# First-layer routing by one-hot products instead of 256 scatters, experts fed by gathers issued four ahead

## The diff under test

In layer 0 the rows are no longer scattered. Each item's rows are stored once, by a plain DMA, to a table in token order (288 floats a row). What stands in each slot is worked out on chip: a slot number is split into its low 7 bits and the rest; for each tile of 128 tokens GpSimd makes the one-hot of the low bits (128 x 8 x 128, two passes), VectorE the one-hot of the high bits times the token's number (128 x 8 x 64, two passes), and TensorE sums their 8 products (128 x 128 by 128 x 64, bf16) into a list of slots; VectorE adds the four tiles' lists of an item up. An extra iteration at the end serves the last item, where VectorE makes two of the four low one-hots. Rows are emptied ahead only for what remains. In the experts, two indirect gathers per expert fetch its 256 rows from the table through the list, four experts ahead, into six row buffers; y and the transposed down weights have three buffers, h two; the loops are unrolled. TensorE's order is up, next expert's transposes, down; VectorE evacuates the next expert's transposes before it makes the hidden values. The scatters of layer 1 are spread in equal quarters over an iteration.

```diff
+
+            def store_rows(b):
+                sp.wait_ge(s["row_rdy"], b + 1)
+                sp.wait_ge(s["gate_rdy"], b + 1)
+                sp.dma_start(rows[rows_of(b), :].rearrange("(t p) w -> p t w", p=P), rowb[0][:, :, :]).then_inc(s["row_out"], 16)
...
-                if layer == 0 and it == -1:
-                    for at_ in range(SPARE, SLOTS, SPARE):
-                        sp.dma_start(rows[at_:at_ + SPARE, :], rows[0:SPARE, :]).then_inc(c.empty0, 16)
-                    for x in c.spares:
-                        sp.dma_start(x, rows[0:SPARE, 0:x.shape[1]]).then_inc(c.empty0, 16)
+                if layer == 0 and prev is not None:
+                    store_rows(prev)
+                if layer == 0 and 0 <= it < len(c.spares):
...
+                elif kind == "list":
+                    dve_made = b == B - 1 and t % 2
+                    pe.wait_ge(s["lo_dve" if dve_made else "lo_pool"], made(b, t))
+                    pe.wait_ge(s["hv_rdy"], 4 * b + t + 1)
+                    for k in range(8):
+                        done = pe.matmul(out[:, 0:N_HI], lo1[t % 2][:, k, :], hv[t % 2][:, k, :], start=k == 0, stop=k == 7)
...
 
+            def high(b, t):
+                spread = hi_f[:, t, :].unsqueeze(2).to_broadcast([P, 8, N_HI])
+                dve.wait_ge(s["idx_rdy"], b + 1)
+                wait(dve, full["list"], 4 * b + t - 1)
+                dve.tensor_tensor(hv[t % 2][:, :, :], c.lanes[:, 0:N_HI].unsqueeze(1).to_broadcast([P, 8, N_HI]), spread,
+                                  ALU.is_equal).then_inc(s["hchain"], 1)
+                dve.wait_ge(s["hchain"], 4 * b + t + 1)
+                dve.tensor_scalar(hv[t % 2][:, :, :], hv[t % 2][:, :, :], c.tok1[:, 0:1], None, ALU.mult).then_inc(s["hv_rdy"], 1)
+
+            def low_bits(b, t):
+                dve.tensor_tensor(lo1[t % 2][:, :, :], c.lanes[:, :].unsqueeze(1).to_broadcast([P, 8, P]),
+                                  lo_f[:, t, :].unsqueeze(2).to_broadcast([P, 8, P]), ALU.is_equal).then_inc(s["lo_dve"], 1)
+
+            def enlist(b, t):
+                got = bank_of("list", t)[:, 0:N_HI]
+                at = 4 * b + t
+                dve.wait_ge(full["list"], at + 1)
+                wait(dve, s["lchain"], at)
+                dve.tensor_scalar(part_[:, :], got, 0.0, float(P * at), ALU.is_gt, ALU.mult)
+                dve.tensor_tensor(listed[:, :], got, listed[:, :], ALU.add).then_inc(evac["list"], 1)
+                dve.wait_ge(evac["list"], at + 1)
...
+            if token is not None:
+                dve.wait_ge(s["lchain"], 4 * B)
+                dve.scalar_tensor_tensor(out=part_[:, :], in0=listed[:, :], scalar=0.0, in1=c.spare1[:, :],
+                                         op0=ALU.is_equal, op1=ALU.mult).then_inc(s["lchain"], 1)
+                dve.wait_ge(s["lchain"], 4 * B + 1)
+                dve.scalar_tensor_tensor(out=token[:, :], in0=listed[:, :], scalar=-1.0, in1=part_[:, :],
+                                         op0=ALU.add, op1=ALU.add).then_inc(s["lchain"], 1)
...
-            cut = [0, NSCAT // 8, NSCAT // 4, NSCAT // 2, NSCAT]
-            for it in range(-3, B + 2):
...
+            def low_bits(b, t):
+                pool.wait_ge(s["idx_rdy"], b + 1)
+                wait(pool, full["list"], 4 * b + t - 1)
+                wait(pool, s["lo_pool"], made(b, t) - 1)
+                pool.tensor_tensor(apart[:, :, :], c.lanes[:, :].unsqueeze(1).to_broadcast([P, 8, P]),
+                                   lo_f[:, t, :].unsqueeze(2).to_broadcast([P, 8, P]), ALU.subtract).then_inc(s["apart_rdy"], 1)
+                pool.wait_ge(s["apart_rdy"], made(b, t))
+                pool.tensor_scalar(lo1[t % 2][:, :, :], apart[:, :, :], 0.0, None, ALU.is_equal).then_inc(s["lo_pool"], 1)
+
+            def place(b, quarter):
+                if layer:
+                    scatter(b, NSCAT // 4 * quarter, NSCAT // 4 * (quarter + 1))
+                elif b < B - 1 or quarter % 2 == 0:
+                    low_bits(b, quarter)
...
+            for it in ITERATIONS:
                 done, prev, nn, n3 = item(it, -2), item(it, -1), item(it, 2), item(it, 3)
-                if layer == 0 and it == 1:
-                    pool.wait_ge(c.empty0, 16 * (SLOTS // SPARE - 1 + len(c.spares)))
+                if done is not None:
+                    place(done, 0)
                 if nn is not None:
                     low(nn, 0)
-                if done is not None:
-                    scatter(done, cut[0], cut[1])
...
                 if done is not None:
-                    scatter(done, cut[1], cut[2])
+                    place(done, 1)
                 if nn is not None:
                     low(nn, 1)
-                if done is not None and prev is not None:
-                    scatter(done, cut[2], cut[3])
+                if done is not None:
+                    place(done, 2)
                 if prev is not None:
                     norm2(prev)
                 if done is not None:
-                    scatter(done, cut[3] if prev is not None else cut[2], cut[4])
...
+    N_ROW, AHEAD = 6, 4
...
-                par = n[1]
-                e = n[0] * 2 + n[1]
-                wait_apart(sp, s["t_full"], at(4, n, -4), s["passed"])
-                wait_apart(sp, s["w_done"], at(1, n, -1), s["passed"])
+            fills = iter(range(SPARE, 2 * SLOTS, SPARE))
+            for e in range(E0):
+                wait(sp, s["dn_full"], e - 1)
+                par = e % 2
                 for p0, n_p, q, f in ((0, P, 0, 0), (0, P, 1, F0), (0, FR, 2, F0 + P), (FR, FR, 2, P)):
-                    sp.dma_start(gu_nat[par][p0:p0 + n_p, q, :],
-                                 gate_up[bass.ds(e, 1), f:f + n_p, :].rearrange("o f h -> f (o h)")).then_inc(weights_in[par], 16)
...
-                if nxt:
-                    load(nxt)
-                if nxt and not isinstance(nxt[0], int) and nxt[1] == 0:
-                    sp.dma_start(rows_next[bass.ds(nxt[0] * SPARE, SPARE), :], rows_next[0:SPARE, :]).then_inc(s["emptied"], 16)
-
-            assert E0 // 2 == 2 * SLOTS // SPARE
-            pipeline(sp, E0, load, iteration)
+                    sp.dma_start(gu_nat[par][p0:p0 + n_p, q, :], gate_up[e, f:f + n_p, :]).then_inc(weights_in[par], 16)
+                sp.dma_start(dn_nat[par][:, :, :], down[e].rearrange("(c p) f -> p c f", p=P)).then_inc(weights_in[par], 16)
+                if e % 2:
+                    for at_ in itertools.islice(fills, 1):
+                        sp.dma_start(rows_next[at_:at_ + SPARE, :], rows_next[0:SPARE, :]).then_inc(s["emptied"], 16)
             sp.wait_ge(s["emptied"], 16 * (2 * SLOTS // SPARE - 1))
 
...
+            def turn(e):
+                par = e % 2
+                pe.wait_ge(rows_in[e % N_ROW], 16 * TILES * (e // N_ROW + 1))
...
+                pe.wait_ge(weights_in[par], 80 * (e // 2 + 1))
...
+            def down_(e):
+                pe.wait_ge(s["h_done"], e + 1)
+                pe.wait_ge(s["dn_evac"], e + 1)
+                wait(pe, s["y_done"], e)
                 for i in range(TILES):
                     for f, n_f in ((0, P), (1, FR)):
...
-            def iteration(cur, nxt):
-                up(cur)
-                if nxt:
-                    turn(nxt)
-                down_(cur)
-
-            pipeline(pe, E0, turn, iteration)
+            turn(0)
+            for e in range(E0):
+                up(e)
+                if e + 1 < E0:
+                    turn(e + 1)
+                down_(e)
 
...
+                dve.wait_ge(s["x_full"], e + 1)
+                wait(dve, s["up_full"], 2 * (e - 1))
+                dve.tensor_copy(xT[e % 2][:, :, :].rearrange("p c s -> p (c s)"), x_b[:, :]).then_inc(s["x_evac"], 1)
+                dve.wait_ge(s["gu_full"], 2 * e + 2)
+                dve.tensor_copy(guT[e % 2][:, 1, :, :].rearrange("p q f -> p (q f)"), gu_b[1][:, 0:3 * P]).then_inc(s["gu1_evac"], 1)
+
+            def hidden(e):
+                dve.wait_ge(s["silu_done"], e + 1)
+                dve.wait_ge(s["up_full"], 2 * e + 2)
+                wait(dve, s["y_full"], e - 1)
+                dve.tensor_tensor(h[e % 2][:, 0, :], u_b[:, 0:CAP0], sg[:, 0, :], ALU.mult)
+                dve.tensor_tensor(h[e % 2][0:FR, 1, :], g_b[0:FR, CAP0:2 * CAP0], sg[0:FR, 1, :], ALU.mult).then_inc(s["h_done"], 1)
...
+            def result(e):
+                dve.wait_ge(s["y_full"], e + 1)
+                wait(dve, added[(e - 3) % 2], 16 * TILES * ((e - 3) // 2 + 1))
                 for i in range(TILES):
...
+            evac(0)
+            for e in range(E0):
+                if e + 1 < E0:
+                    evac(e + 1)
+                hidden(e)
+                result(e)
 
...
+            def gather(e):
+                wait(pool, s["y_done"], e - N_ROW + 1)
+                wait(pool, s["x_full"], e - N_ROW + 1)
                 for i in range(TILES):
```

(91 more changed lines are left out.)

199 lines of the change are left out of this document (87 added, 112 removed), and 1 row of the table TRIPS.

## The computation

```python
x = x + tanh(g_xattn[0]) * L0_xattn(layernorm(x), ctx, ctx, mask, ...)   # 16 heads, causal
x = x + tanh(g_ffn[0])   * L0_ffn(layernorm(x), ...)                     # 32 experts, top 8
x = x + tanh(g_xattn[1]) * L1_xattn(layernorm(x), ctx, ctx, mask, ...)   # 16 heads
x = x + tanh(g_ffn[1])   * L1_ffn(layernorm(x), ...)                     # 8 experts, top 2

def L0_ffn(hidden_states, gate_weight, gate_up_proj, down_proj):         # CAPACITY = 256
    probs = softmax(x @ gate_weight.T)
    topw, topi = top_k(probs, 8);  topw = topw / topw.sum(-1)
    oh = one_hot(flat_e, 32)
    pos = (cumsum(oh) * oh).sum(-1) - 1              # slot of the token within its expert
    buf = zeros((32, 256, H)).at[flat_e, pos].set(flat_x, mode='drop')
    gate, up = split(einsum('ech,efh->ecf', buf, gate_up_proj), 2)
    eo = einsum('ecf,ehf->ech', silu(gate) * up, down_proj)
    out = sum over the 8 choices of eo[flat_e, pos] * topw, 0 where pos is over capacity
```

## The kernel as it stood

| | before |
|---|---|
| time, median of 3 (range) | 2247.1 us (2244.53 to 2263.38) |
| profiled execution, its own time | 2246.81 us |
| span of its trace | 2245.0 us |
| TensorE matmul busy | 1853.2 us (83%) |
| VectorE busy | 1075.9 us (48%) |
| ScalarE busy | 807.8 us (36%) |
| GpSimd busy | 761.0 us (34%) |
| mean TensorE clock granted | 0.921 of full |
| DMA moved | 237.52 MB, mean 106 GB/s |

### Profiler output for the unedited kernel

One profiled execution on the slowest core, in us unless ns is written; L12 is line 12 of the kernel. 1 busy time (PEld: TensorE's weight loads), 2 busy tenths in 40 slices (PEclk: granted clock), 3 DMA queues, 4 the chain that ended last, 5 costly groups with the idle time before them and its releaser, 6 DMA issues. The chain is left out here.

```text
span 2245.0 us, 30633 instructions
## 1 busy us (share of the span) xinstructions
PE 1853.2 (83%) x10235; PEld 1036.2 (46%) x10235; DVE 1075.9 (48%) x2838; ACT 807.8 (36%) x1652; POOL 761.0 (34%) x669
## 2 busy tenths in 40 slices
PE   2669999998960788883689999999992899999995
PEld 1335555555430565551234444444331466666664
DVE  3556766666630333333487888777831121222111
ACT  1235655555530222220246666666670111111110
POOL 1211267556576233331311133222123233333322
PEclk9889999999965899985799999999996899999998
DMA  3583455323100677862333343243112333333323
GB/s 92 156 247 117 135 179 177 107 77 81 32 20 1 187 194 194 209 153 69 121 106 95 106 136 98 74 122 110 51 44 91 88 74 76 76 74 71 70 31 94
DMA packets 219528, 237.52 MB, mean 106 GB/s; under 512 B 42514, under 2 KB 210241, under 8 KB 218504
## 3 DMA queue, kind: packets, MB, share of 16 engines
q1 hardware_dynamic: 182538, 192.19, 28.4%
q0 software_dynamic: 36864, 43.75, 9.8%
HBM read 164.96 MB, written 130.05 MB: 131 GB/s over the span
## 5 line engine op out<-in xcount | busy, mean ns | idle before, releaser
L763 DVE TENSOR_REDUCE nmx<-mxb 128x1 f32<-128x512 f32 (+3 forms) x1024 | 585.8, 584 | 264.8 <-PE mxb L619 149.8
L671 ACT ACTIVATE pt<-stb 128x512 f32<-128x512 f32 (+3 forms) x1024 | 497.9, 519 | 370.3 <-PE stb L632 201.9
L616 PE MATMUL mxb<-kst,qst 96*128 96x512 bf16 (+4 forms) x1024 | 355.5, 351 | 61.8 <-DVE nmx L763 52.3
L993 POOL DMA_INDIRECT rows<-rowb,idx x320 | 315.8, 987 | 186.8 <-DVE idx L899 94.2
L629 PE MATMUL stb<-qst,kst 99*128 99x512 bf16 (+4 forms) x1024 | 348.3, 347 | 19.3 <-DMA qst<-m3T 17.2
L643 PE MATMUL ob<-pt,va 128*32 128x512 f32 (+3 forms) x2048 | 233.7, 528 | 1.6 <-ACT pt L671 1.1
L1297 PE MATMUL e_h_bank<-e_xT,e_w 128*128 128x512 f32 x512 | 225.9, 600 | 6.1 <-ACT e_xT L1337 5.4
L1311 PE MATMUL e_y_bank<-e_w,e_h 128*128 128x256 f32 x1024 | 226.9, 379 | 0.0
L629 PEld LDWEIGHTS stb<-qst,kst 102*128 102x128 bf16 (+1 forms) x1024 | 100.0, 99 | 257.8 <-ACT pt L671 160.1
L1311 PEld LDWEIGHTS e_y_bank<-e_w,e_h 128*128 128x128 f32 x1024 | 192.9, 190 | 31.8 <-issue 7.2
L976 POOL TENSOR_TENSOR qk<-qk,parts 128x1024 f32<-128x1024 f32 x32 | 68.1, 2128 | 404.3 <-ACT qk L704 216.9
(11 more groups left out here) (195 smaller groups left out, 2339.2 us busy)
## 6 DMA issues: line engine op xcount, KB each, us to landing
qk_parts<-parts SPq DMA_DIRECT2D x16, 1536.0 KB, 6.4
qst<-qk_parts SPq DMA_DIRECT2D x384, 64.0 KB, 2.2
kst<-qk_parts SPq DMA_DIRECT2D x384, 64.0 KB, 2.2
rows<-rows SPq DMA_DIRECT2D x16, 1060.0 KB, 7.0
e_w<-in_L_ffn_w SPq DMA_DIRECT2D x16, 1024.0 KB, 7.5
e_row<-rows SPq DMA_DIRECT2D x32, 289.0 KB, 5.0
crow<-in_ctx SPq DMA_DIRECT2D x16, 512.0 KB, 4.1
x_after_l<-xres SPq DMA_DIRECT2D x16, 512.0 KB, 3.3
```

What stands on the lines that cost most here:

```text
L616: last = pe.matmul(out[:, 0:nk], qst[par][0:rows_used, h, qt * P:(qt + 1) * P], kst[par][0:rows_used, h, 0:nk], start=True, stop=not causal)
L671: act.activation(pt[:, u % 8, q_from(kt):S], stb[(STEPS * b + u) % N_ST][:, q_from(kt):S], ACT.Exp, scale=SCALE).then_inc(s["st_free"], 1)
L763: dve.tensor_reduce(nmx[:, qt, h:h + 1], mxb[(STEPS * n + u) % N_MX][:, 0:k_to(qt)], AX.X, ALU.max, negate=True).then_inc(s["max_free"], 1)
L993: pool.indirect_dma_start(rows, bass.IndirectOffsetOnAxis(idx[b % 2][:, i, k:k + 1], 0), rowb[b % 2][:, i, :], None, bounds_check=LAST_ROW ...
```

## Timing with the edit

Run time went down by 2.6%.

The changed kernel takes 2192.87 us (median of 10 runs, 2185.04 to 2198.19), the kernel before 2249.11 us (median of 10, 2238.76 to 2263.38). The ratio is 0.9743, with a 95% interval of 0.9719 to 0.9768: 56 us faster.

A forecast was written before the change was run, and what follows sets the result against it. The prediction saw TensorE held by GpSimd's serial scatters behind layer 0's attention and by waits for rows in the experts. It summed 2247 - 45 - 36 + 18 = 2184 us, range 2148 to 2222.

The forecast's parts named there:

- three terms: Layer 0: 45 us less in the gap behind attention, 36 less in the experts, 18 more for the list.
- the two gains: Layer 0: 45 us from the gap between attention and experts, 36 us from the experts' wait for rows.
- the list's cost: Layer 0's attention: list products, weight loads and small VectorE work, partly hidden, add 18 us.
- The gap was put at 45 us less: Between layer 0's attention and experts: scatters go, a list of some 15 us and the experts' start replace them.
- The experts were to gain 36 us: Layer 0's experts: gathers four ahead remove a 50 us wait for rows, of which 36 us is gained.
- a share of 0.95: Layer 0's experts: with bytes unchanged, a shorter stage brings the DMA engines from 0.78 to about 0.95.
- The strongest way to the other side: Attention: one-hot waits stall 32 tiles 3 us each, experts keep their pace; 2298 us, chance 0.06 of over 1% slower.

## Review

### Why the prediction was right, and where its terms were off

The main cause of the 56 us is that the change takes away two waits. One is the gap behind layer 0's attention, where GpSimd wrote rows by scatters of 1.28 us each, one after the other, while TensorE stood still: from the last attention product to the first expert it fell from 99.3 to 70.6 us. Behind the last item's slot numbers 48.0 us of scatters gave way to a list of 18.5 us. The other is TensorE's wait for an expert's rows, 22.8 us in 120 before and 0.0 after; an expert went from 8.56 to 7.73 us. With the expert side alone put into the kernel before, it took 2224.72 us, 25 us of the 56; the routing side brought the other 32. The prediction, 2184 us from 2148 to 2222, named both waits and holds the 2192.87 us. Its three terms were less good than their sum: by the traces each of the two gains was put some 16 to 18 us too high and the list's cost 17 us too high, so part of the hit is luck.

The gap was put at 45 us less; it is 28.7. The step that failed is that the 80 us from 660 to 740 us were counted as scatters that go, and only the list behind them (some 15 us) and the experts' start (about as long as before) were put in their place. The list took 18.5 us and the start 8.0 us, where it took 13.5 before, so these two were near in sum. But of the scatters that went only 48.0 us stood behind the slot numbers. The rest of the gap is the routing chain of the last item, which stays: it ended 37.7 us behind the last product in the kernel before, at 675.4 us with scatters of the item before it beside it, and 44.1 us in the changed one, because the list of the item before the last stands in it. With that list left out the chain took 32.8 us and the gap was 59.6 us, 11 us shorter.

The experts were to gain 36 us of a wait of 50, held back by DMA engines that a shorter stage would bring to a share of 0.95. From first to last row they gained 25.7, and 7.5 of it went into a longer tail of adds. The reason given was wrong. The share stayed at 0.79, and when it did rise, to 0.96 with 251 to 260 GB/s in the run with two arrays told of below, TensorE was busy all the time. What holds the end of the stage is the chain of adds: each expert's two accumulating transfers wait until those of the expert before have landed in memory, since both may add to the same token. With TensorE's other wait, 0.87 us per expert for the hidden values, taken away, the time stayed (2197.22 us); with one gather of two taken from GpSimd besides, it did not fall either (2208.01); with both gathers back and the adds of odd experts sent to a second array, so that an add waits only for that of the expert two before, it fell to 2150.05 us and an expert took 6.62 us. The changed kernel's adds advance by 7.97 us per expert, TensorE by 7.73, and the difference is the longer tail. So TensorE's wait for the hidden values was a second limit just under the first; the second array was not run with that wait in place.

The Trainium skill, page "Perfetto Trace Analysis", section "Summary: the profiler window per engine type", says that for a DMA issued by GpSimd the profile shows the time until the descriptors are written, and not the movement of the data. The trace agrees: an add's instruction takes 1.58 us, and the add lands 4.3 us after its issue in the median (3.7 to 9.4 us, in the kernel with VectorE's old order). Reading GpSimd as free when its instruction ends would miss the chain.

The list was to cost the attention 18 us net; the attention became 1.4 us longer in the trace. The step that failed is the size of the list, and that the scatters' own cost was left out. The list costs 40 us for the six items whose products stand ahead of the attention's end: without them the attention ended at 592.4 us, with it at 632.6 and 632.7 in two kernels with the same granted clock, 1.00; the changed kernel's trace has 639.1 at a clock of 0.98. But the scatters of the same six items cost 24.9 us in the kernel before, as leaving them out there showed, and a single wait of 17.2 us for the shift rows, which SyncE issued behind the emptying of the rows, is gone too. The 18 us should have been the difference of two costs, and the prediction sized the first alone. The strongest way to the other side, list steps that stall TensorE by 3 us each, came true in the gap only (4.45 and 3.17 us at two steps of the item before the last); in the steady state TensorE waited 4.2 us in all for one-hots. Of the list's price 13.6 us are TensorE's own longer work and 26.7 us idle time, 19.0 of them waits for VectorE's maxima; the scatters' price came by the same wait, 26.3 us with them and 9.1 without.

### What to carry to other kernels

When work is replaced, price what goes as well as what comes, in the stage where each stands: here about 40 us of new cost and 42 us of old cost (24.9 and 17.2) met in the same attention and left almost nothing to see. Before a difference of a few us between two traces is priced, compare their granted clocks: 6.5 of 46.7 us were the clock here. When a wait is taken away, look for the next serial chain before reckoning with shares of busy time; transfers that add to the same array and wait for each other set a pace that no engine's row shows, and it takes the time to landing to see it. In a software pipeline the last item pays for everything that is queued in front of its chain, so shorten what the item before it still has to do there.

### What the runs showed of the hardware

Three of VectorE's small operations on SBUF took four to eight times their median at worst, while GpSimd ran an operation of its own. The instructions that write hv and listed in layer 0's attention of the changed kernel (ns: least, median, most):

```profile
L966 DVE TENSOR_TENSOR hv<-lanes,hi_f x25: 661/681/2652, 251.6 to 638.4; 128x512 bf16<-128x512 bf16 x25
L969 DVE TENSOR_SCALAR hv<-hv,tok x25: 352/353/1871, 254.3 to 639.1; 128x512 bf16<-128x512 bf16 x25
```

```profile
L981 DVE TENSOR_TENSOR listed<-work,listed x24: 202/212/214, 256.9 to 630.8; 128x64 f32<-128x64 f32 x24
L983 DVE TENSOR_TENSOR listed<-listed,part__0 x24: 224/226/1877, 257.1 to 631.0; 128x64 f32<-128x64 f32 x24
```

The two additions are alike, but the first takes one input from PSUM and never exceeds 214 ns, the second takes both from SBUF and goes from 226 to 1877 ns. Of the 24 second additions 10 overlap a one-hot subtraction of GpSimd; these took 0.40 to 1.88 us, and each ended within 0.1 us of the subtraction's end. Of the other 14, 13 took 0.22 to 0.23 us, and one beside GpSimd's second pass 0.45. The multiplication of hv that starts at 683.91 us takes 1.87 us and ends 0.15 us behind a subtraction of GpSimd (683.23 to 685.63 us), where its median is 0.35. The longest instructions of L966, 2.65 us, stand beside a subtraction of GpSimd that the kernel before has too, and not beside a one-hot. The Trainium skill, page "SBUF — State Buffer", section "Who interferes with whom", says that VectorE and GpSimd share a port pair, that a VectorE instruction with two SBUF inputs contends with a GpSimd instruction that reads SBUF, and that one with at most one SBUF input, outside the two-port modes, does not. The two additions agree with it, 1877 and 214 ns at the most. It is part of the list's price: VectorE was busy 77.7 us longer in the attention, 13 us an item, where the prediction reckoned with 6. What the three instructions L966, L969 and L983 took above their medians makes 26 us of it, an estimate from their busy times of 26.7, 13.8 and 16.9 us.
